# Token projections with a fifth pass of 64 rows, two such passes on the two halves of the array

### What does this kernel compute?

```python
h = concatenate([cls_tok, tok(x)], axis=1)            # 128 x 197 x 192
h = h + attn(layernorm(h)); h = h + ffn(layernorm(h))
# attn(x):
proj = x @ w_in + b_in                                # 192 -> 4*192
x_proj, z_proj, v1, v2 = split(proj, 4, axis=-1)
y = conv(x_proj) * v1 * v2 * silu(z_proj)
return (y + x_short) @ w_out + b_out
```

### What does the change do?

The mean over the 192 normalised channels is zero, so the last channel is minus the sum of the others. The weights of the last channel are subtracted from those of all others, and the last channel's row is free: it takes ones in the tokens and the bias in the weights. The fifth pass then has 64 rows. It exists in two forms, on rows 0 to 63 and on rows 64 to 127 of the array, and is put first in its sum; one product of each form are issued back to back (z and v1 of one position with v2 of the other; the two halves of x_proj), each into its own bank. The other four passes of each sum follow. ACT and DVE write the high part of channels 128 to 191 on both halves of the partitions (`xb_up`, `xb_pair`) where they wrote `xb_pair` and `xb_one` before. The weights are prepared by three more subtractions on DVE.

```diff
-KTOK = (128, 128, 128, 128, PART[1] + NBIAS)
...
+            sp.dma_start(w_last[:, :], rep(w_in[DIM - 1, :], 128)).then_inc(win_loaded, 16)
...
+                nc.gpsimd.memset(xn[p][:, :, DIM + PART[1] - 1:], 1.0).then_inc(ones_set, 1)
...
-                    nc.scalar.activation(xb_one[s][0:PART[1], :], xnT[s][0:PART[1], 1, 2:2 + QUAD, :], ACT.Copy).then_inc(xb_one_ready, 1)
+                    nc.scalar.activation(xb_pair[s][0:PART[1], :], xnT[s][PART[1]:, 1, 2:2 + QUAD, :], ACT.Copy).then_inc(xb_up_ready, 1)
...
+            nc.vector.tensor_tensor(win[:, 0, 0:4 * DIM], win[:, 0, 0:4 * DIM], w_last[:, :], ALU.subtract).then_inc(win_less, 1)
+            for hf in range(2):
+                nc.vector.tensor_copy(win[:, hf, 4 * DIM:], node_inP[:, hf, :]).then_inc(win_nodes, 1)
+            for p0 in (0, PART[1]):
+                rows = slice(p0, p0 + PART[1] - 1)
+                nc.vector.tensor_tensor(win[rows, 1, 0:4 * DIM], win[rows, 1, 0:4 * DIM], w_last[rows, :], ALU.subtract).then_inc(win_less, 1)
...
             def stacked(o, lhs, rhs):
-                for k in range(len(KTOK)):
-                    last = nc.tensor.matmul(o, lhs(k), rhs(k), start=(k == 0), stop=(k == len(KTOK) - 1))
+                for k in range(4):
+                    last = nc.tensor.matmul(o, lhs(k), rhs(k), start=False, stop=(k == 3))
                 return last
+            def corner(o, r, lhs, rhs):
+                rows = slice(PART[1] * r, PART[1] * (r + 1))
+                nc.tensor.matmul(o, lhs(4 + r)[rows], rhs(4 + r)[rows], start=True, stop=False)
...
-                rows = (wa_hi, wa_lo, wa_hi, wb_hi, wb_lo)
+                rows = (wa_hi, wa_lo, wa_hi, wb_hi, wb_lo, wb_lo)
...
-                    rows = (xa_hi[p], xa_hi[p], xa_lo[p], xb_pair[p], xb_one[p])
+                    rows = (xa_hi[p], xa_hi[p], xa_lo[p], xb_pair[p], xb_pair[p], xb_up[p])
...
                         for q in range(2):
-                            last = stacked(ps[:, 2 + 3 * pr_ + q, 0:2 * DIM], tok(2 * pr_ + q, 2 * pr_ + q + 1), weights(DIM, 3 * DIM))
-                        last.then_inc(zv_in_psum, 1)
-                        for q in range(2):
-                            last = stacked(ps[:, 4 + 3 * pr_, DIMN * q:DIMN * (q + 1)], tok(2 * pr_ + q, 2 * pr_ + q + 1),
-                                           weights(3 * DIM, NWIN))
+                            corner(zv[q], 0, one[q], weights(DIM, 3 * DIM))
+                            corner(v2[1 - q], 1, one[1 - q], weights(3 * DIM, NWIN))
+                            last = stacked(zv[q], one[q], weights(DIM, 3 * DIM))
+                            if q == 1:
+                                last.then_inc(zv_in_psum, 1)
+                            last = stacked(v2[1 - q], one[1 - q], weights(3 * DIM, NWIN))
                         last.then_inc(zv_in_psum, 1)
...
+                            for mh in range(2):
+                                corner(ps[0:HALF, mh, :], mh, weights(mh * HALF, (mh + 1) * HALF), tok(0, QUAD))
```

More of the change, by code:

```diff
@@ L72 @@
 PART = (128, DIM - 128)
-NBIAS = 2
-KTOK = (128, 128, 128, 128, PART[1] + NBIAS)
 KMIX = (128, PART[1] + 1)
@@ L180, in build @@
     nodes = pr2.take("nodes", [NODEX, DIM + PART[1]])
+    nodes_s = pr2.take("nodes_shifted", [NODEX, DIM + PART[1]])
     node_m = pr2.take("node_mean", [NODEX, 1])
@@ L189, in build @@
     win = once.take("win", [128, 2, NWIN])
-    win_b = once.take("win_b", [PART[1] + NBIAS, NWIN])
-    win_bh = once.take("win_bh", [PART[1] + NBIAS, NWIN], F32R)
+    w_last = once.take("w_last", [128, 4 * DIM])
     xnT = [r2.take(f"xnT{s}", [128, 2, QUAD + 2, 128]) for s in range(2)]
@@ L197, in build @@
     wb_hi = r2.take("wb_hi", [128, NWIN], F32R)
-    wb_lo = r2.take("wb_lo", [PART[1] + NBIAS, NWIN], F32R)
+    wb_lo = r2.take("wb_lo", [128, NWIN], F32R)
     hin = [r2.take(f"hin{s}", [128, QUAD, HCOL]) for s in range(2)]
@@ L203, in build @@
     xb_pair = [r2.take(f"xb_pair{s}", [128, QUAD * 128], F32R) for s in range(2)]
-    xb_one = [r2.take(f"xb_one{s}", [PART[1] + NBIAS, QUAD * 128], F32R) for s in range(2)]
+    xb_up = [r2.take(f"xb_up{s}", [128, QUAD * 128], F32R) for s in range(2)]
     silu = [r2.take(f"silu{p}", [128, 2, DIM]) for p in range(2)]
@@ L271, in build @@
     LATE_STEPS = 3
-    BIAS_STEP = 20
+    BIAS_STEP = 21
     carried = S("carried")
@@ L295, in build @@
     pool_step = S("pool_step")
-    win_loaded, win_split, win_his, win_nodes, bias_cleared = S("win_loaded"), S("win_split"), S("win_his"), S("win_nodes"), S("bias_cleared")
+    win_loaded, win_split, win_his, win_nodes, win_less = S("win_loaded"), S("win_split"), S("win_his"), S("win_nodes"), S("win_less")
     hin_loaded = [S(f"hin_loaded{s}") for s in range(2)]
-    xn_ready, xnT_in_psum, xnT_ready, xn_hi_ready, xn_lo_ready, xb_one_ready = (
-        S("xn_ready"), S("xnT_in_psum"), S("xnT_ready"), S("xn_hi_ready"), S("xn_lo_ready"), S("xb_one_ready"))
+    xn_ready, xnT_in_psum, xnT_ready, xn_hi_ready, xn_lo_ready, xb_up_ready = (
+        S("xn_ready"), S("xnT_in_psum"), S("xnT_ready"), S("xn_hi_ready"), S("xn_lo_ready"), S("xb_up_ready"))
     ones_set = S("ones_set")
@@ L516, in _ @@
             for p0 in (0, PART[1]):
-                sp.dma_start(win[p0:p0 + PART[1], 1, 0:4 * DIM], w_in[128:DIM, :]).then_inc(win_loaded, 16)
-            sp.dma_start(win_b[0:PART[1], 0:4 * DIM], w_in[128:DIM, :]).then_inc(win_loaded, 16)
-            sp.dma_start(win_b[PART[1]:PART[1] + NBIAS, 0:4 * DIM], rep(b_in, NBIAS)).then_inc(win_loaded, 16)
+                sp.dma_start(win[p0:p0 + PART[1] - 1, 1, 0:4 * DIM], w_in[128:DIM - 1, :]).then_inc(win_loaded, 16)
+                sp.dma_start(win[p0 + PART[1] - 1:p0 + PART[1], 1, 0:4 * DIM], rep(b_in, 1)).then_inc(win_loaded, 16)
+            sp.dma_start(w_last[:, :], rep(w_in[DIM - 1, :], 128)).then_inc(win_loaded, 16)
             def load_hin(i, s):
@@ L713, in norm @@
                 hold(pool, xn_normed, i + 1)
-                nc.gpsimd.tensor_copy(xn[s][:, :, DIM:], xn[s][:, :, 128:DIM]).then_inc(xn_ready, 1)
+                nc.gpsimd.tensor_copy(xn[s][:, :, DIM:DIM + PART[1] - 1], xn[s][:, :, 128:DIM - 1]).then_inc(xn_ready, 1)
             xn_normed = S("xn_normed")
+            pool.wait_ge(hin_loaded[0], 16)
+            for p in range(2):
+                nc.gpsimd.memset(xn[p][:, :, DIM + PART[1] - 1:], 1.0).then_inc(ones_set, 1)
             norm(0, 0, 0)
@@ L842, in _ @@
             bands(act_e, tile)
-            act_e.wait_ge(win_loaded, 80)
-            act_e.wait_ge(win_nodes, 3)
+            act_e.wait_ge(win_less, 1)
+            act_e.wait_ge(win_nodes, 2)
             nc.scalar.activation(wa_hi[:, :], win[:, 0, :], ACT.Copy).then_inc(win_his, 1)
-            nc.scalar.activation(win_bh[:, :], win_b[:, :], ACT.Copy).then_inc(win_his, 1)
+            act_e.wait_ge(win_less, 3)
             nc.scalar.activation(wb_hi[:, :], win[:, 1, :], ACT.Copy).then_inc(win_his, 1)
@@ L864, in step2 @@
                             wait(act_e, zv_in_psum, 4 * i - 4)
-                        nc.scalar.activation((xa_hi, xb_pair)[hf][s][:, :], xnT[s][:, hf, 2:2 + QUAD, :], ACT.Copy).then_inc(xn_hi_ready, 1)
-                    nc.scalar.activation(xb_one[s][0:PART[1], :], xnT[s][0:PART[1], 1, 2:2 + QUAD, :], ACT.Copy).then_inc(xb_one_ready, 1)
+                        if hf == 0:
+                            nc.scalar.activation(xa_hi[s][:, :], xnT[s][:, 0, 2:2 + QUAD, :], ACT.Copy).then_inc(xn_hi_ready, 1)
+                        else:
+                            nc.scalar.activation(xb_up[s][PART[1]:, :], xnT[s][PART[1]:, 1, 2:2 + QUAD, :], ACT.Copy).then_inc(xn_hi_ready, 1)
+                    nc.scalar.activation(xb_pair[s][0:PART[1], :], xnT[s][PART[1]:, 1, 2:2 + QUAD, :], ACT.Copy).then_inc(xb_up_ready, 1)
                     act_e.wait_ge(halo_ready, 1 + i)
@@ L964, in _ @@
             own(nc.vector.tensor_copy(nodes[:, DIM:], nodes[:, 128:DIM]))
+            own(nc.vector.tensor_scalar(nodes_s[:, :], nodes[:, :], nodes[:, DIM - 1:DIM], None, ALU.subtract))
             own(nc.vector.bn_stats(cls6[:, :], cls_h[:, 0:DIM]))
@@ L976, in _ @@
                 own(nc.vector.tensor_copy(node_inP[:, hf, :], ps[:, 6 + hf, 0:NODEX]))
-                own(nc.vector.memset(node_inP[:, hf, NODEX - 1:], -1.0 / (DIM * DIM ** 0.5)))
+                own(nc.vector.memset(node_inP[:, hf, NODEX - 1:], 0.0))
             dve.drain().then_inc(prep_dve, 1)
@@ L1110, in _ @@
             bands(dve, tile_outer)
[L1113 to L1116, removed]
+            dve.wait_ge(win_loaded, 96)
+            nc.vector.tensor_tensor(win[:, 0, 0:4 * DIM], win[:, 0, 0:4 * DIM], w_last[:, :], ALU.subtract).then_inc(win_less, 1)
[4 more added lines that the diff above has]
+                nc.vector.tensor_tensor(win[rows, 1, 0:4 * DIM], win[rows, 1, 0:4 * DIM], w_last[rows, :], ALU.subtract).then_inc(win_less, 1)
             dve.wait_ge(win_his, 1)
@@ L1120, in _ @@
             dve.wait_ge(win_his, 2)
```

(43 more changed lines are left out.)

### What does the profiler show before the change?

One profiled execution on the slowest core, in us unless ns is written; L12 is line 12 of the kernel. 1 busy time (PEld: TensorE's weight loads), 2 busy tenths in 40 slices (PEclk: granted clock), 3 DMA queues, 4 the chain that ended last, 5 costly groups with the idle time before them and its releaser, 6 DMA issues. The chain is left out here.

```text
span 1567.0 us, 33941 instructions
## 1 busy us (share of the span) xinstructions
PE 1471.0 (94%) x11884; PEld 1387.5 (89%) x11884; DVE 1192.0 (76%) x2406; ACT 1040.6 (66%) x2326; POOL 744.7 (48%) x891
## 2 busy tenths in 40 slices
PE   5199999999999999996999999999998989999998
PEld 4099999999999999995899999999988988888886
DVE  3368899998898999987877777777763447887886
ACT  0078777788887777885666766666652437777776
POOL 0022323323332233229766667676620018999996
PEclk9599999999999999997999999999998999999999
DMA  5784433345555433423687765656647658999995
GB/s 170 231 295 168 184 141 142 148 167 195 195 195 194 148 141 148 150 83 119 212 229 227 218 213 180 192 178 183 189 155 252 227 190 268 306 306 312 305 313 194
DMA packets 163297, 315.94 MB, mean 202 GB/s; under 512 B 11930, under 2 KB 71806, under 8 KB 161249
## 3 DMA queue, kind: packets, MB, share of 16 engines
q1 hardware_dynamic: 162401, 312.80, 60.0%
q10 hardware_dynamic: 768, 1.48, 0.4%
HBM read 204.55 MB, written 108.98 MB: 200 GB/s over the span
## 5 line engine op out<-in xcount | busy, mean ns | idle before, releaser
L1319 PE MATMUL psum<-wf_parts,xT_hi 128*128 128x388 f32 x1568 | 325.3, 349 | 0.8 <-ACT xT_hi L804 0.8
L710 POOL TENSOR_SCALAR xn<-hin 128x192 f32<-128x192 f32 x200 | 234.6, 1184 | 122.7 <-DMA hin<-h_tokens 122.5
L1319 PEld LDWEIGHTS psum<-wf_parts,xT_hi 128*128 128x128 f32 x1568 | 267.0, 189 | 1.2 <-ACT xT_hi L804 1.2
L1030 DVE TENSOR_TENSOR xT_lo<-psum,xT_hi 128x1024 fp32r<-128x1024 f32 x196 | 238.0, 1214 | 33.6 <-ACT xT_hi L804 33.5
L1307 PE MATMUL psum<-ident,patch 128*128 128x128 f32 x1568 | 205.6, 275 | 35.9 <-DVE patch L383 35.8
L804 ACT ACTIVATE xT_hi<-psum 128x1024 fp32r<-128x1024 f32 x196 | 200.9, 1025 | 57.6 <-PE psum L1307 57.4
L1307 PEld LDWEIGHTS psum<-ident,patch 128*128 128x128 f32 x1568 | 171.0, 141 | 38.5 <-issue 36.1
L1322 PE MATMUL psum<-wf_parts,xT_lo 128*128 128x194 f32 x1568 | 203.2, 272 | 0.0
L1322 PEld LDWEIGHTS psum<-wf_parts,xT_lo 128*128 128x128 f32 x1568 | 202.8, 191 | 0.0
L1457 PE MATMUL psum<-w_out_sb,sh 128*128 128x224 f32 (+1 forms) x800 | 167.9, 355 | 0.1
L811 ACT ACTIVATE psum<-band 128x768 f32<-128x768 f32 x196 | 158.8, 810 | 0.0
(11 more groups left out here) (163 smaller groups left out, 3299.3 us busy)
## 6 DMA issues: line engine op xcount, KB each, us to landing
band<-in_x SPq DMA_DIRECT2D x12, 6048.0 KB, 22.1
gates<-gate SPq DMA_DIRECT2D x50, 448.0 KB, 2.8
gy<-gates SPq DMA_DIRECT2D x50, 448.0 KB, 4.8
src<-x_proj SPq DMA_DIRECT2D x48, 448.0 KB, 4.7
hin<-h_tokens SPq DMA_DIRECT2D x50, 390.0 KB, 4.3
hb<-h_tokens SPq DMA_DIRECT2D x50, 390.0 KB, 4.7
x_proj<-proj SPq DMA_DIRECT2D x100, 192.0 KB, 2.1
h_tokens<-htile SPq DMA_DIRECT2D x14, 1365.0 KB, 5.9
```

The costliest lines, as they stand in the source:

```text
L710: ins = nc.gpsimd.tensor_scalar(xn[s][:, q, 0:DIM], hin[s][:, q, 0:DIM], hin[s][:, q, DIM:DIM + 1], hin[s][:, q, DIM + 1:DIM + 2], ALU.sub ...
L1030: nc.vector.tensor_tensor(xT_lo[ww % 2][:, :, :].rearrange("p c b -> p (c b)"), ps[:, k:k + 2, :].rearrange("p k b -> p (k b)"), xT_hi[ww ...
L1319: nc.tensor.matmul(o, hi[:, c, :], wf_parts[:, c, :], start=(c == 0), stop=False)
```

### What were the times without the change?

| what | value |
|---|---|
| median of the times | 1567.55 us |
| profiled execution: time / span | 1569.01 us / 1567.0 us |
| whole span, busy | PE 1471.0, DVE 1192.0, ACT 1040.6, POOL 744.7 us |
| granted TensorE clock, mean | 0.975 |
| 900 to 1000 us (projections), busy | PE 100.00, DVE 76.13, ACT 68.17, POOL 65.52 us; granted clock 1.00; DMA 0.65 |
| the stretch's longest waits of others for PE, 760 to 1140 us | ACT xnT 52.5 us, ACT silu 50.0 us, ACT proj 21.8 us |
| convolution stage, 24 products of 32 rows and up to 194 columns from 1213.79 us on | 1.01 us together |
| transition from tokens to projections | POOL's first normalisation 712.33 to 717.46 us; DVE's last operation on the weights ends at 713.12 us; first transposes at 717.61 us |

### Faster or slower?

Run time went up by 3.6%.

The kernel after the change takes 1625.01 us (median, 1623.72 to 1626.6), against 1567.55 us before: the ratio is 1.0364 (95% interval 1.035 to 1.0378), 57.5 us slower. The direction was forecast; the size was 36 us by the forecast and is 57.5 us, outside its range of 1543 to 1620.

A forecast was written before the change was run, and what follows sets the result against it. It took PE, busy without a gap in the projection stage, as the bound. 1567.5 - 33 (overlap) + 70 (changes of rows) + 1 (transition) = 1605 us; it predicted 1604 us, 8 times in 10 between 1543 and 1620.

The forecast's parts named there:

- PE alone bounds the projection stage: Projection stage, about 720 to 1172 us: PE is busy without a gap, so a change to its sequence counts undiluted, 50 times.
- the pairs overlap and save 0.67 us per step: Projection steps: four 224-column passes and one 512-column pass run beside others, saving at best 0.67 us per step, 33 us in all.
- a change of rows makes the array wait: Projection steps: each change between 128 and 64 rows, 10 per step, waits until the running product has nearly left the array.
- the price of one change: Projection steps: 0.14 us per change of rows, between 0.12 and 0.16; 1.4 us per step, 70 us in all.
- changes that cost nothing: Projection steps, other side: changes between 128 and 64 rows cost next to nothing, pairs overlap 0.55 us per step, 1541 us; faster 0.25.
- About 1 us for the transition: Transition: extra weight preparation on DVE, about four 1 us operations beside POOL's first normalisation, counted as 1 us.

### Why the direction was right and the size too small

The main cause of the measured outcome: PE's array is used with all 128 rows by most products and as two halves of 64 rows by the new pairs, and each switch from the one to the other costs PE 0.183 to 0.19 us. The new kernel makes 10 of them in each of 50 steps, 92 us, and saves 33 us of products. One number shows it alone: with the fifth pass of the kernel before cut from 66 to 64 rows and nothing else changed, 20 switches per step, the kernel took 182.3 us longer. Four counts of switches were measured:

| kernel | switches per step | time | step |
|---|---|---|---|
| before; and the changed kernel with 66 rows in place of 64 | 0 | 1567.5; 1569.0 us | 8.92; 8.91 us |
| changed, the 64-row products gathered in three groups | 6 | 1594.5 us | 9.49 us |
| changed | 10 | 1625.0 us | 10.10 us |
| changed, both products of a pair on one half | 10 | 1661.2 us | 10.76 us |
| before, with 64 rows in place of 66 and nothing else | 20 | 1749.8 us | 12.59 us |

- That PE alone bounds the projection stage, where the tokens are projected in 50 steps, and that nothing dilutes a difference there, was right: 50 x 1.18 us by the step are 59 us, and 57.5 were measured. The other engines only rested more.
- That the pairs overlap and save 0.67 us per step was right, though argued from 32-row products of another stage: with both products of a pair on the same half the step is 0.66 us longer and the kernel 36.2 us slower.
- That a change of rows makes the array wait was right. It was read from three lines at the start of the kernel, where a 65-row product started 0.22 us behind a 32-row one and two 32-row ones 0.10 us apart. The Trainium skill, "TensorEngine Tiling (Array Packing)", Key Properties, says that a change of tiling mode, not of tile, drains TensorE. The runs agree: in the kernel with the 64-row products gathered in groups, those on changing halves show no wait among themselves, and each change to or from 128 rows does.
- The step that failed is the price of one change: "I estimate 0.14 us per change, between 0.12 and 0.16: 1.4 us per step, 70 us in all". It measured 0.183 to 0.19 us, 92 us in all, and 1567.5 - 33 + 92 + 1 would have been 1627.5 us against 1625 measured. The estimate held one part where there are two. It counted the running product's end that its successor no longer covers, up to all of it, 0.16 us; the successor in fact starts about 0.07 us before that end as the profile shows it, so this part is only 0.08 to 0.10 us. It left out that the new product's weights are not loaded ahead: the load starts with the product itself, and the product lasts 0.44 in place of 0.34 us (0.07 to 0.10 us more over all widths), and its successor waits as long. So the first part was priced too high and the second at nothing. Both could have been read at the start of the kernel before. The 32-row product of 19.99 us lasts 0.29 us, to 20.28, and the 65-row one starts at 20.21, again 0.07 before the end; and its load starts with it:

```profile
20.21 0.40 PEld L1281 LDWEIGHTS psum<-filt_basis,filt_w 65*96 65x96 f32 x2
```

- The Trainium skill, "TensorE: Matmul & The Clock Gate", Part 2, says that weight loads are pulled ahead of running matmuls where the row groups don't conflict or the load goes to the background weight buffer. The trace agrees for products of one kind (a load stands one product ahead) and shows that none is pulled across a change (0.00 to 0.01 us ahead at each change that the trace holds from 800 to 1100 us).
- The upper bound of the range, 1620 us, came from the same underpriced term: at 0.16 us per change the sum is about 1615 us. The lower one, 1543 us, was held open for changes that cost nothing; with 64 rows in place of 66 in the kernel before, which moved it by 182.3 us, that case is gone.
- About 1 us for the transition fits: the kernel with all of the change but the 64 rows takes 1.5 us more than the kernel before, hardly more than the runs differ.

What stays open is the price of a change into products narrower than these (all changes of the projection stage follow or precede products of 128 to 512 columns), and whether the late load by itself lengthens the first product.

### What carries over to other kernels?

Half-height products that run side by side among full ones pay only if a group of them saves more than its two changes of rows cost. Here a pair saved 0.11 us (224 columns) or 0.23 us (512) and the two changes cost 0.37, so no pair by itself paid. With the products gathered in three groups per step the kernel was still 27 us slower than before, though its middle group, with three pairs' worth of overlap (0.45 us), came out 0.09 us ahead. By the same prices all of them in one group would gain 0.67 - 0.37 = 0.3 us per step, about 15 us; that is an estimate, and no run tried whether the waits for the banks allow it. Where the row count of one pass among full ones is free to choose, don't let it fall to 64, or the pass slows its neighbours too; two rows fewer than 66 cost 11.8% here. Products of 65 rows show no such cost: in the output stage of the kernel before they alternate with 128-row ones, all in plain float32, and eight of 224 columns take 1.52 us, 0.85 ns per column, where the 128-row ones of 384 columns beside them take 0.84. And when a trace shows a stall at one place, price it by the whole disturbed sequence, up to the distance behind the first product after it: here half of the price was paid there.

### What did the runs show of the hardware?

- Cutting a lone pass from 66 to 64 rows changes how PE runs it: 0.37 us to its successor in place of 0.17 (384 columns), and 0.10 more in front of it. PE's busy time doesn't show it (100.00 of 100 us in either case, at a granted clock of 1.00); the busy time of the weight loads does (92.24 us before, 77.12 after, 66.85 with 20 changes per step).
- Two products of 64 rows on different halves start 0.00 to 0.01 us apart and, inside a group, last as long as full ones of their width (0.26 and 0.34 us for 224 and 384 columns); the overlap was worth 0.66 us per step of 0.67 possible.
- The cost per change hardly depends on the number of changes or on pairing: 0.19 us (6 per step, in groups), 0.184 (10, on one half), 0.185 (10, in pairs), 0.183 (20). About half of it lies in front of the first product of the new kind and half behind it.
